# The query-key weight fold: three products of rounded parts in place of one full-precision product, split by GpSimd

## The edit

GpSimd waits for the fold's weights, rounds each 512-column piece into QKH and writes the rest over the raw weights (QKL lies on the same columns of STG). It does this between its query subtraction and its wout subtraction, four groups of two roundings and two subtractions, and releases each group to TensorE by itself. TensorE takes high x high, high x low and low x high (`three`) where it took one full-precision product. QKH lies where Wvo's result comes later.

```diff
+        QKH = place("QKH", F32R, 4096, M + 28672)
+        QKL = place("QKL", F32R, 4096, 11776)
...
-            def fold0(name, n, raw, loaded, k0=0, k1=KC):
+            def fold_qk(n, k0=0, k1=KC):
                 if k0 == 0:
-                    pe.wait_ge(loaded, 16)
-                    begin((name, n))
-                o = psum((name, n))
+                    begin(("Wqk", n))
+                o = psum(("Wqk", n))
                 for k in range(k0, k1):
-                    last = pe.matmul(o[:, :], raw[:, 512 * k + P * n:512 * k + P * (n + 1)],
-                                     raw[:, 2048 + 512 * k:2048 + 512 * (k + 1)], start=(k == 0), stop=(k == KC - 1))
+                    if n == 0:
+                        pe.wait_ge(qk_split, k + 1)
+                    last = three(o[:, :], [w[:, 512 * k + P * n:512 * k + P * (n + 1)] for w in (QKH, QKL)],
+                                 [w[:, 2048 + 512 * k:2048 + 512 * (k + 1)] for w in (QKH, QKL)], k == 0, k == KC - 1)
...
                 low_rest(WQO[:, 2048:4096][:, c], STG[:, c], WQO[:, c]).then_inc(wq_split_rest, 1)
+            pool.wait_ge(fold0_in[0], 16)
+            raw = STG[:, 4096:8192]
+            for k in range(KC):
+                for at in (512 * k, 2048 + 512 * k):
+                    pool.tensor_copy(QKH[:, at:at + 512], raw[:, at:at + 512]).then_inc(qk_high, 1)
+                for i, at in enumerate((512 * k, 2048 + 512 * k)):
+                    pool.wait_ge(qk_high, 2 * k + i + 1)
+                    last = pool.tensor_tensor(QKL[:, at:at + 512], raw[:, at:at + 512], QKH[:, at:at + 512].bitcast(F32), ALU.subtract)
+                last.then_inc(qk_split, 1)
             pool.wait_ge(wout_high, 1)
```

More of the change, by code:

```diff
@@ L296, in perceiver_blocks @@
         weights_summed, weights_ready = sem("weights_summed"), sem("weights_ready")
+        qk_high, qk_split = sem("qk_high"), sem("qk_split")
         vo_high, vo_low, xf_made = sem("vo_high"), sem("vo_low"), sem("xf_made")
@@ L572, in values0 @@
                     filled(("O", g, i), last)
-            def fold0(name, n, raw, loaded, k0=0, k1=KC):
+            def fold_qk(n, k0=0, k1=KC):
                 if k0 == 0:
-                    pe.wait_ge(loaded, 16)
-                    begin((name, n))
-                o = psum((name, n))
+                    begin(("Wqk", n))
+                o = psum(("Wqk", n))
                 for k in range(k0, k1):
-                    last = pe.matmul(o[:, :], raw[:, 512 * k + P * n:512 * k + P * (n + 1)],
-                                     raw[:, 2048 + 512 * k:2048 + 512 * (k + 1)], start=(k == 0), stop=(k == KC - 1))
+                    if n == 0:
+                        pe.wait_ge(qk_split, k + 1)
+                    last = three(o[:, :], [w[:, 512 * k + P * n:512 * k + P * (n + 1)] for w in (QKH, QKL)],
+                                 [w[:, 2048 + 512 * k:2048 + 512 * (k + 1)] for w in (QKH, QKL)], k == 0, k == KC - 1)
                 if k1 == KC:
-                    filled((name, n), last)
-            fold_qk = lambda n, *part: fold0("Wqk", n, STG[:, 4096:8192], fold0_in[0], *part)
+                    filled(("Wqk", n), last)
             def fold_vo(n):
```

## The program it belongs to

```python
x = x + _L0_xattn_ref(_layernorm(x), ctx_512, Wq, Wkv_expand, Wout)   # 16 heads, softmax
x = x + _L0_attn_ref(_layernorm(x), qkv, o_proj, gamma, beta)
...
def _L0_attn_ref(x, qkv, o_proj, gamma, beta):
    q = x_norm @ qkv[:, :KEY]
    k = x_norm @ qkv[:, KEY:2 * KEY]
    ...
    scores = jnp.einsum('bsk,btk->bst', q, k) * scale
```

## Baseline

| what | us |
|---|---|
| time, median of three | 558.01 |
| profiled execution: its own time / span | 558.28 / 556.5 |
| TensorE busy | 533.6 (96%) |
| VectorE busy | 357.7 (64%) |
| ScalarE busy | 281.1 (51%) |
| GpSimd busy | 165.9 (30%) |
| GpSimd idle before the output weights' subtraction, waiting for ScalarE | 21.3 |
| VectorE's shift for the first softmax (L1616), start and length | 23.30, 1.23 |
| ScalarE's first exponential (L1203), start | 25.35 |

### Profiler output for the unedited kernel

One profiled execution on the slowest core, in us unless ns is written; L12 is line 12 of the kernel. 1 busy time (PEld: TensorE's weight loads), 2 busy tenths in 40 slices (PEclk: granted clock), 3 DMA queues, 4 the chain that ended last, 5 costly groups with the idle time before them and its releaser, 6 DMA issues.

```text
span 556.5 us, 7737 instructions
## 1 busy us (share of the span) xinstructions
PE 533.6 (96%) x2890; PEld 428.1 (77%) x2890; DVE 357.7 (64%) x710; ACT 281.1 (51%) x518; POOL 165.9 (30%) x200
## 2 busy tenths in 40 slices
PE   6999999999999998999999989989999999999997
PEld 3666787867788875888788778879987877777775
DVE  5888469788799975655565578689655443454400
ACT  5786523497854347563564554543255544663200
POOL 5213630504664051221121136200013324585000
PEclk9999999999999999999999999999999999999999
DMA  8504313260160404213020020301005341200000
GB/s 319 236 2 152 147 81 152 75 228 1 25 268 1 162 1 170 85 21 141 1 96 1 1 94 1 144 1 53 1 1 198 135 154 53 96 10 0 1 38 38
DMA packets 8100, 47.08 MB, mean 85 GB/s; under 512 B 896, under 2 KB 1280, under 8 KB 5120
## 3 DMA queue, kind: packets, MB, share of 16 engines
q1 hardware_dynamic: 8064, 46.59, 22.2%
HBM read 45.54 MB, written 1.05 MB: 84 GB/s over the span
## 4 chain that ended last, share of the span: by engine, by line
PE 64%; DVE 20%; ACT 9%; issue 4%; POOL 1%; DMA 1%; SPq 0%; DVEq 0%; ACTq 0%
PE bank L484 13%; PE bank L486 12%; PE bank L485 12%; PE bank L581 2%; DVE STG L1999 2%; PE bank L863 2%; PE bank L822 2%; PE bank L496 2%; PE bank L1079 2%; PE bank L1080 2%; PE bank L1078 2%; DVE CONST L1531 2%; PE bank L747 1%; PE bank L569 1%; POOL STG L2099 1%
## 5 line engine op out<-in xcount | busy, mean ns | idle before, releaser
L2140 POOL TENSOR_SCALAR PW<-PW,CONST 128x256 f32<-128x256 f32 x64 | 29.8, 478 | 116.2 <-DVE CONST L1900 107.3
L2061 POOL TENSOR_TENSOR RING<-STG,RING 128x512 fp32r<-128x512 f32 (+1 forms) x27 | 31.6, 1199 | 78.8 <-DVE NX L1557 40.3
L1999 DVE TENSOR_TENSOR STG<-STG,bank 128x512 f32<-128x512 f32 x33 | 22.5, 683 | 33.1 <-ACT STG L1467 33.0
L484 PE MATMUL bank<-XT,RING 128*128 128x512 f32 (+1 forms) x104 | 38.3, 368 | 2.3 <-DVE STG L1999 1.4
L1399 ACT ACTIVATE PW<-bank,CONST 128x256 f32<-128x256 f32 x32 | 15.2, 474 | 49.4 <-DVE CONST L1886 49.3
L486 PE MATMUL bank<-XT,RING 128*128 128x512 f32 (+1 forms) x104 | 37.2, 357 | 0.0
L485 PE MATMUL bank<-XT,RING 128*128 128x512 f32 (+1 forms) x104 | 37.1, 357 | 0.0
L719 PE MATMUL bank<-FCT,XT 128*128 128x512 f32 x128 | 31.2, 396 | 0.4 <-DVE X L1704 0.2
L747 PE MATMUL bank<-PJT,HT 128*128 128x512 f32 x128 | 30.4, 394 | 0.9 <-ACT HB L1298 0.7
L2006 DVE TENSOR_TENSOR HS<-STG,HS 128x512 fp32r<-128x512 f32 x22 | 18.7, 850 | 16.0 <-ACT HS L1472 16.0
L484 PE MATMUL bank<-WO,CC 128*128 128x512 f32 x64 | 26.6, 416 | 2.3 <-DVE CC L1504 1.3
(11 more groups left out here) (330 smaller groups left out, 1616.8 us busy)
## 6 DMA issues: line engine op xcount, KB each, us to landing
STG<-in_queries SPq DMA_DIRECT2D x4, 2176.0 KB, 8.8
STG<-in_mlp SPq DMA_DIRECT2D x11, 704.0 KB, 4.1
STG<-in_values SPq DMA_DIRECT2D x4, 1280.0 KB, 6.1
STG<-in_fc SPq DMA_DIRECT2D x4, 1024.0 KB, 6.0
STG<-in_pj SPq DMA_DIRECT2D x4, 1024.0 KB, 4.8
STG<-in_fold_qk SPq DMA_DIRECT2D x1, 2048.0 KB, 10.1
STG<-in_fold_vo SPq DMA_DIRECT2D x1, 2048.0 KB, 7.5
WDF<-in_wd SPq DMA_DIRECT2D x2, 1024.0 KB, 7.7
```

What stands on the lines that cost most here:

```text
L484: pe.matmul(o, w[0], m[0], start=start, stop=False, skip_group_check=shared)
L1999: dve.tensor_tensor(hh[k % 2], sg[k % 2], bank[bank_of[x] + 1][:, :], ALU.mult).then_inc(*freed(x))
L2061: last = pool.tensor_tensor(dst[:, s], raw[:, s], high[:, s].bitcast(F32), ALU.subtract)
L2140: last = pool.tensor_scalar(pw[:, b % 4, i, :], pw[:, b % 4, i, :], mxs[:, u + 4 + i:u + 5 + i], 1.0, ALU.mult, ALU.mult)
```

## Measured

New time over old: 1.0123, so slower.

The changed kernel takes 565.28 us (median of four runs, 565.21 to 565.68) against 558.13 us before: 7.15 us slower. The runs of both kernels compare at a ratio of 1.0123 (95% interval 1.0107 to 1.0139).

The account below looks back on a forecast made before the run. TensorE was taken to set the pace where the fold runs, the first softmax to hang on VectorE's tiny chain. Softmax 8 us later, less 2 us from the fold: 558.0 + 6 = 564.0 us, range 556.5 to 568.5.

Parts of the forecast that it names:

- GpSimd begins at once, at about 18 us: Fold weights issued at 7.5 us land 10.1 us later; GpSimd, done with query subtractions at 17.8 us, starts then.
- Each tiny operation waits for one GpSimd operation: VectorE's reciprocal square root before the first softmax: VectorE and GpSimd exclude each other, each 0.16 us operation waiting for one.
- Ten operations, six roundings at 0.67 us and four subtractions at 1.25 us, 9 us in all: VectorE's last ten tiny operations before the first softmax wait for GpSimd: 4.0 + 5.0 = 9 us.
- 0.8 us of it is slack: Before the first exponential, about 0.8 us of the 9 us is slack, so the first softmax moves 8 us.
- The fold gives back 2 of its 2.7 us: Fold on TensorE: sixteen products save 2.7 us, about 2 kept, as VectorE releases the last softmax groups.
- The strongest other side: Roundings don't exclude VectorE, or weights land after the tiny chain; fold's gain stays, 556.3 us; faster by over 0.2%: 0.21.

Follow-up runs that it names:

- half pieces: Against the changed kernel, every GpSimd rounding and subtraction split in two of 256 columns, same work and start; 569.96 us, ratio to before 1.0208.
- mixed pieces: Against the changed kernel, GpSimd's first two groups in pieces of 256 columns, last two in 512; ten runs, 561.23 to 568.85 us, ratio to before 1.0124.

## Review

### Why the prediction was right

**The main cause.** GpSimd's roundings and subtractions start at 17.5 us, in the moment in which VectorE begins the reciprocal square root on which the first softmax hangs, and each tiny operation of that chain then waits for the GpSimd operation that is running. The chain takes 10.74 us where it took 2.39, and all that hangs on the first softmax moves with it: the kernel takes 7.15 us longer. With one wait that lets GpSimd start only after the chain, and nothing else changed, the kernel went from 565.28 to 558.24 us, as fast as before the change (ratio 1.0001, interval 0.9991 to 1.0010). With GpSimd's split kept and the fold put back to full precision it took 565.93 us. The loss is in where GpSimd's work lies, not in the fold.

**The forecast** was 564.0 us, made of 8 us of delay in the first softmax and 2 us won back in the fold; 565.28 us was measured. Step by step:

- *GpSimd begins at once, at about 18 us.* It began at 17.49 us, right behind its query subtraction; the weights, issued at 7.3 us with 9.8 us to landing, were there.
- *Each tiny operation waits for one GpSimd operation.* Shown by the trace: 0.52 us under a rounding, 1.2 us under a subtraction, 0.16 us before. The forecast read this from one earlier operation that took 1.24 us where its like takes 0.17, and its sentence, that VectorE and GpSimd exclude each other on such operations, says more than this one row. The runs show it for the chain's operations of 128x4: in the change, and in the runs with the fold in full precision, with half pieces and with mixed pieces, all twelve take 0.30 to 1.22 us, to the end of a GpSimd operation; in the two runs that hold GpSimd back all twelve take 0.16 to 0.17 us. The other way round, a pair of roundings takes 2.16 to 2.17 us beside L1619 or L1626 in those two runs, and 1.17 or 1.18 us otherwise. Not every operation takes part: of those that meet GpSimd's list, the two-input ones in SBUF last longer (L1619: 1.52 us in the change, 1.79 us with GpSimd held back, 1.22 us alone), and those with an operand in PSUM (1.79 us for four), the reduction (1.22 us) and the reciprocal of 128x16 (0.25 us at 27.80 us with GpSimd held back) take what they take alone. Scalar operations of 128x4 wait as well (0.52 and 1.20 us), but one of 128x1, at 166.97 us of the trace before, took 0.15 us in the middle of a GpSimd multiplication (166.53 to 167.82 us). What lies behind this no run shows.
- *Ten operations, six roundings at 0.67 us and four subtractions at 1.25 us, 9 us in all.* There were twelve, six and six, at 0.58 us (1.17 us for two) and 1.25 us, of which the 2.39 us that the chain took before have to be taken: it grew by 8.35 us, and the first softmax's scaling and shift start 8.1 us later. That the forecast's 9 us came so near is partly luck: three misses (too few operations, too long a rounding, no own time taken off) nearly cancel.
- *0.8 us of it is slack.* The slack was as forecast: before, the shift ended at 24.53 us and the exponential began at 25.35; after, at 32.93 and 32.96, so 0.8 us went into it. But the shift itself lasted 0.3 us longer (1.52 against 1.23 us), beside a GpSimd subtraction, so the first exponential moved by 7.6 us and the forecast's 8 us was 0.4 too much.
- *The fold gives back 2 of its 2.7 us, since the last softmax groups wait for VectorE and not for the fold.* The reason was right, but the term was mis-sized. On TensorE a group of four products fell from 3.44 to 2.84 us, so that all sixteen save 2.4 us there; on the path they are worth 565.93 - 565.28 = 0.65 us, and 0.45 us where GpSimd is held back (558.69 us with the fold in full precision against 558.24), neither clear of the runs' scatter. The fold fills TensorE's time between softmax steps, and with a shorter filling TensorE waits 1.04 us for VectorE before the last softmax's transposes and 0.75 us for ScalarE's copies before the attention output's. Some of the first wait may be GpSimd's doing again: VectorE was held 0.8 us there by the subtraction of the output weights. No run moved that subtraction, so whether it would free a part of the fold's gain is open.
- *The strongest other side, no blocking by the roundings or weights that land after the chain, 556.3 us.* Neither happened; and even with GpSimd out of the chain's way the kernel took 558.2 us and not 556.3, since so little of the fold's gain reaches the path.

Together: 7.6 us later minus 0.65 won back is 6.95 us, against 6.9 us in the span and 7.15 us in the time. Of the 1.3 us between 564.0 and 565.28 the fold's term makes up 1.35, and the delay's 0.4 goes the other way; the rest lies in the time before and in the scatter.

### What to carry to other kernels

GpSimd was idle here and yet not a free engine: before work is put on it, look at what VectorE does in the same microseconds. The chain of tiny linked VectorE operations with operands in SBUF was a bad neighbour for it, since each of them took 0.5 to 1.2 us, until a GpSimd operation ended, for 0.16 us of work; one wait that moved GpSimd's start behind the chain took the whole loss away (565.28 to 558.24 us). And what TensorE saved in filler between steps of another engine was worth only what that engine left: 2.4 us of products were half a microsecond of time.

### What the runs showed beyond that

- A VectorE operation waited for much more than one GpSimd operation. With roundings and subtractions of 256 columns one of 1.2 us took 8.95 us, until GpSimd's list of some fifteen more operations was at its end, in a kernel that took 568.6 to 570.3 us in every run. Halving the pieces nearly halved the time of the tiny operations (0.52 to 0.31 us, 1.2 to 0.67 us), and yet the kernel was still 4.7 us slower than with whole ones (569.96 against 565.28).
- With the pieces mixed, one program took 561.2 to 562.3 us in four of ten runs and 568.3 to 568.9 us in four others, where the change with GpSimd held back until VectorE's chain was through stayed within 557.4 to 558.7 us. That who gets the next turn differs between executions is argued from these times, for the only execution traced is one of 562.25 us, in which an operation of that length waited 0.6 us; why, stays open.
- The pause of TensorE (4.34 us up to 29.27 us) is followed by a lower granted clock, 0.50 from 30 to 32 us. The stretch from 28 to 31 us after the change, in the view by stretches (us; busy of TensorE, weight loads, VectorE, ScalarE, GpSimd; then the granted clock):

```profile
28.00:31.00 3.00, 1.73 (x8) 0.68 (x8) 2.89 (x6) 0.00 (x0) 3.00 (x5) 0.74 0.00 0
```

The 0.74 is a mean over the stretch: the granted clock was 1.00 from 26 to 28 us, 0.50 from 30 to 32 us, 0.59 from 32 to 33 and 1.00 again from 33. Before the change it was 1.00 in all stretches from 20 to 36 us. In the changed kernel products of 0.39 us took 0.54 to 0.80 us until 33 us. That cost nothing, since TensorE waited another 1.98 us for VectorE right after them, at 36.88 us. In the kernel with pieces of 256 columns it did cost: after a pause of 10.39 us the transposes and products up to the next scores took 5.76 us (39.42 to 45.18) where the change took 4.14 (36.88 to 41.02).
